# Reordering SBUF buffers so that a 576-byte bias table stands behind the matmul operands (fp32r decoder stack)

### Which function is being tuned?

```python
def _L1_attn_ref(x, wq, wk, wv, wo):          # H=32, KV=8, HD=128
    q = (x @ wq).reshape(B, T, H, HD).transpose(0, 2, 1, 3)
    k = (x @ wk).reshape(B, T, KV, HD).transpose(0, 2, 1, 3)
    v = (x @ wv).reshape(B, T, KV, HD).transpose(0, 2, 1, 3)
    q = q * cos + _rotate_half(q) * sin
    k = k * cos + _rotate_half(k) * sin
    k, v = jnp.repeat(k, rep, axis=1), jnp.repeat(v, rep, axis=1)
    scores = jnp.einsum('bhtd,bhsd->bhts', q, k) * (1.0 / np.sqrt(HD))
    scores = jnp.where(mask, scores, -jnp.inf)
    att = jax.nn.softmax(scores, axis=-1)
    out = jnp.einsum('bhts,bhsd->bhtd', att, v)
    return out.transpose(0, 2, 1, 3).reshape(B, T, H * HD) @ wo

def _L1_xattn_ref(query, kv, Wq, bq, Wkv, bkv, Wo, bo):   # same heads, keys from kv, biases
    q = (query @ Wq + bq).reshape(B, L, NKV, G, HDIM)
    k_, v_ = jnp.split(kv @ Wkv + bkv, 2, axis=-1)
    ...
    scores = jnp.einsum('blkgd,bmkd->bkglm', q, k_) * scale
    o = jnp.einsum('bkglm,bmkd->blkgd', jax.nn.softmax(scores, axis=-1), v)
    return o.reshape(B, L, NHEAD * HDIM) @ Wo + bo

x = _layernorm(x + _L0_attn_ref(...));  x = _layernorm(x + _L0_xattn_ref(...))
x = _layernorm(x + _L0_ffn_ref(...));   x = _layernorm(x + _L1_attn_ref(...))
x = _layernorm(x + _L1_xattn_ref(...)); x = _layernorm(x + _L1_ffn_ref(...))
```

### What does the change do?

Only the order of allocation changes. `tbias` (576 bytes = 512 + 64) moves from behind `wol` to behind `row`, and `cst` (the constants, 2,912 bytes, with the identity matrix that the transposes use in its first 512 bytes) moves ahead of `kvm` (4,352 bytes = 8 x 512 + 256). So qT, KT, VT, Vh, Vl, prob, sm, m1, m2, PTh, PTl, OTh and OTl all move down by 576 bytes in each partition, cst by 576 + 4,352 bytes, and the other small tables as far as the order says. x, xTh, xTl, cTh, cTl, raw, wth, wtl, woh and wol stay where they are. Taken from the start of x, every buffer from qT to OTl lay 64 bytes past a multiple of 512 and now lies on one; cst lay 320 bytes past one and now lies on one; kvm lay 64 past and now lies 352 past. No instruction is added, removed or moved.

```diff
@@ -75,7 +75,6 @@
         raw = sb("raw", [P, RING, D])
         wth, wtl = sb("wth", [P, WT], F32R), sb("wtl", [P, WT], F32R)
         woh, wol = sb("woh", [P, WO], F32R), sb("wol", [P, WO], F32R)
-        tbias = sb("tbias", [P, SLOTS * 8])
         qT = sb("qT", [P, REP, TOK])
         KT = sb("KT", [P, TOK])
         VT = sb("VT", [P, 2, HALF])
@@ -85,9 +84,10 @@
         m1, m2 = sb("m1", [P, 2, D]), sb("m2", [P, 2, D])
         PTh, PTl = sb("PTh", [P, D], F32R), sb("PTl", [P, D], F32R)
         OTh, OTl = sb("OTh", [P, D], F32R), sb("OTl", [P, D], F32R)
+        cst = sb("cst", [P, CONSTS])
         kvm = sb("kvm", [P, B, P + XH])
-        cst = sb("cst", [P, CONSTS])
         row = sb("row", [P, D + NE])
+        tbias = sb("tbias", [P, SLOTS * 8])
         stats = sb("stats", [P, B, 6])
         mv = sb("mv", [P, B, 2])
         vare = sb("vare", [P, B])
```

### Where does the old version spend its time?

How to read it: one execution, slowest core, us unless ns; L and a number is a source line. 1 busy time by engine, 2 the same in 40 slices (tenths; PEclk the granted TensorE clock), 3 DMA queues, 4 the chain that set the end, 5 groups by cost and what they waited for, 6 DMA issues and landing times.

```text
span 1400.4 us, 20362 instructions
## 1 busy us (share of the span) xinstructions
PE 1351.3 (96%) x6832; PEld 1115.5 (80%) x6832; DVE 820.8 (59%) x1525; ACT 605.7 (43%) x1745; POOL 447.8 (32%) x379
## 2 busy tenths in 40 slices
PE   7879999999999999999989999999999999999988
PEld 6666788888888888888877888888888888888766
DVE  4475876868686877687775434343434343434656
ACT  6451343434343434334354545354545454545420
POOL 4542343424353434344333312121212122221210
PEclk9989999999999999999999999999999999999999
DMA  6110010202010101011110201010101010111001
GB/s 216 23 46 24 23 54 8 60 15 60 15 52 22 52 22 45 30 37 37 38 38 0 61 16 60 15 60 15 52 22 52 22 52 22 45 30 46 23 1 60
DMA packets 30417, 55.15 MB, mean 39 GB/s; under 512 B 3504, under 2 KB 3760, under 8 KB 30384
## 3 DMA queue, kind: packets, MB, share of 16 engines
q1 hardware_dynamic: 30096, 54.20, 12.5%
q10 hardware_dynamic: 288, 0.52, 0.2%
HBM read 52.62 MB, written 2.10 MB: 39 GB/s over the span
## 4 chain that ended last, share of the span: by engine, by line
PE 76%; DVE 16%; issue 5%; ACT 2%; POOL 1%; DMA 0%; SPq 0%; DVEq 0%; ACTq 0%; POOLq 0%
PE ps L202 22%; PE ps L206 21%; PE ps L205 21%; PE ps L585 7%; PE ps L566 4%; DVE m L760 3%; DVE wol L197 2%; DVE OTl L789 1%; ACT prob L697 1%; DVE m L756 1%; DVE x L301 1%; DVE stats L264 1%; DVE x L795 1%; DVE nmax L807 1%; DVE xTl L241 1%
## 5 line engine op out<-in xcount | busy, mean ns | idle before, releaser
L885 POOL TENSOR_TENSOR prob<-prob,rsum 128x512 f32<-128x512 f32 x128 | 133.3, 1041 | 564.6 <-DVE rsum L813 564.6
L202 PE MATMUL ps<-xTh,wtl 128*128 128x512 f32 x680 | 280.1, 412 | 2.6 <-DVE xTl L241 1.6
L206 PE MATMUL ps<-xTh,wth 128*128 128x512 f32 x680 | 268.1, 394 | 0.0
L205 PE MATMUL ps<-xTl,wth 128*128 128x512 f32 x680 | 267.1, 393 | 0.0
L795 DVE TENSOR_TENSOR x<-ps,x 128x512 f32<-128x512 f32 x128 | 88.2, 689 | 270.3 <-PE ps L206 269.4
L202 PE MATMUL ps<-woh,OTl 128*128 128x512 f32 x528 | 211.5, 400 | 8.4 <-DVE OTl L789 7.9
L206 PE MATMUL ps<-woh,OTh 128*128 128x512 f32 x528 | 208.8, 395 | 0.0
L205 PE MATMUL ps<-wol,OTh 128*128 128x512 f32 x528 | 208.8, 395 | 0.0
L741 ACT ACTIVATE OTh<-ps 128x512 fp32r<-128x512 f32 x128 | 76.2, 595 | 274.0 <-PE ps L206 273.9
L185 POOL TENSOR_TENSOR wtl<-raw,wth 128x512 fp32r<-128x512 f32 x108 | 143.5, 1330 | 73.4 <-ACT wth L179 73.4
L206 PEld LDWEIGHTS ps<-xTh,wth 128*128 128x128 f32 x680 | 127.4, 187 | 30.2 <-issue 0.8
(11 more groups left out here) (174 smaller groups left out, 2149.5 us busy)
## 6 DMA issues: line engine op xcount, KB each, us to landing
raw<-in_w_tile SPq DMA_DIRECT2D x108, 256.0 KB, 2.7
raw<-in_w_out SPq DMA_DIRECT2D x72, 256.0 KB, 2.6
qT<-in_ctx SPq DMA_DIRECT2D x8, 256.0 KB, 5.9
x<-in_x SPq DMA_DIRECT2D x8, 256.0 KB, 6.0
out<-x SPq DMA_DIRECT2D x8, 256.0 KB, 2.5
row<-in_rows ACTq DMA_DIRECT2D x2, 256.0 KB, 4.0
cst<-in_consts SPq DMA_DIRECT2D x1, 300.0 KB, 4.5
row<-in_rows SPq DMA_DIRECT2D x1, 256.0 KB, 5.4
```

The source lines that it names most:

```text
L202: mm = pe.matmul(o, wl, xh, start=first, stop=False)
L205: pe.matmul(o, wh, xl, start=False, stop=False)
L206: return pe.matmul(o, wh, xh, start=False, stop=last)
L885: pool.tensor_tensor(four(prob[:, n, :]), four(prob[:, n, :]), rsum[:, n, :].unsqueeze(2).to_broadcast([P, 4, P]), ALU.mult).then_inc(sf.p ...
```

### What were the times without the change?

| | us |
|---|---|
| median of 3 runs | 1402.11 |
| lowest, highest | 1397.73, 1403.56 |
| span of the profiled execution | 1400.4 |
| PE busy (matmul) | 1351.3 (96%) |
| PEld busy (weight load, overlaps PE) | 1115.5 (80%) |
| DVE, ACT, POOL busy | 820.8, 605.7, 447.8 |

### Did it help?

The kernel now needs 0.56% less time.

The kernel after takes 1393.57 us in the median of 5 runs (1392.49 to 1394.94), against 1402.11 us before: a ratio of 0.9944 with a 95% interval of 0.9930 to 0.9957, or some 8 us less. The profiled execution has a span of 1390.1 us, 10.3 us less than that of before. The instructions of every engine are the same, in the same order.

What follows compares the result with a forecast made beforehand. The prediction took TensorE to bound the kernel. Alignment in the value step was worth 0 to -1.2 us and other engines' gains nothing, below the spread of times, so it forecast no change: 1401.5 us, range 1396 to 1406 us.

Steps and rivals of the forecast that it cites:

- TensorE bounds the kernel: Whole kernel: TensorE's matmuls are busy for 1351.3 of 1400.4 us, and it holds 76% of the chain that ended last.
- The change acts only through the cost of access at another address: Whole kernel: no instruction is added or removed, so only the cost of one access at another address can differ.
- Operands 64 bytes off cost at most 3 ns a matmul: 512-column products: xTh against wth, aligned, takes 393 ns; PTh against Vh, both 64 bytes off, 396 ns.
- The price was multiplied by 384 matmuls: Value step, three products: 3 x 128 x 3 ns gives at most 1.2 us from alignment.
- 128-column matmuls might all carry a hidden price, 1379 us: Three 128-column rows, 233.9 us: 10% off would save 23.4 us; chance of faster by over 0.5% is 0.07.
- an operand off the grid is not the dearer one: Transposes with the off-grid identity: reading x, on a multiple, takes 286 ns; reading prob, also off, 274 ns.

### Why the forecast of no change was wrong

The main cause: the change removes 8.5 us because the output projection's 1,584 matmuls of 512 columns follow each other at 227 ns instead of 233 ns, once its weights (the slices of OTh and OTl) no longer lie 64 bytes off the grid. The grid means the addresses at a multiple of 512 bytes from x, where woh and wol, which the projection moves, lie in both kernels. (48 of the 1,584 are matmuls of the routed part with the same operands.) The projection's three groups went from 629.1 to 620.0 us of TensorE time, 9.1 of the 10.3 us by which the profiled span fell. Moving OTh and OTl alone onto that grid, with all else as before, took 1390.42 us (ratio 0.9920, 0.9904 to 0.9937); pushing them alone 64 bytes off it, with all else as after, took 1401.56 us (1.0004). Each ratio in this part is to the kernel before timed beside that run, whose median lay between 1400.72 and 1402.11 us. The routed part's groups that move woh and wol against PTh and PTl show the same for other weights: 395 ns for wol with PTh wherever PTh was off the grid, 389 or 390 ns where it was on, whatever the place of OTh and OTl.

- **TensorE bounds the kernel.** Right. Its busy time and the span both fell by 10.3 us. A price of a few ns on a matmul goes straight into the time here, because the matmuls run back to back; nothing else has to move.
- **The change acts only through the cost of access at another address.** Right, and the instructions are the same on every engine. But the address itself was the wrong thing to ask about. Moving every buffer by 64 bytes together, which puts OTh and OTl at the same remainder as in the slow kernel, took 1392.06 us (0.9941), as fast as the change. Moving all by 384 bytes, to true multiples of 512, took 1394.10 us (0.9946). The places of the buffers relative to each other decide. The change was described by distances from x; in the compiled program x and the operands lie 128 bytes past multiples of 512.
- **Operands 64 bytes off cost at most 3 ns a matmul.** This step failed, in two ways. The clean case was taken to be the projection of x (xTh against wth, 393 ns), with 396 ns for PTh against Vh, of the value product (probabilities by values), as the one that is off. But 393 ns is not a clean figure: after the change that product still takes 393 ns, while the value product and the projection of OTh stand at 390. The x product, on the grid all along, has intervals of 231 and of 235 to 237 ns beside those of 226 to 228 (after the change, from the start of xTh against wtl to the next), so it hid half of the price; why it has them was not found. Then the value product had both its operands off by the same 64 bytes, while the output projection had its weights off and its moving operand on. With both of the projection's operands off by 64 the kernel took 1398.02 us (0.9973), and with the weights alone off 1401.56 us (1.0004): a pair that is off together is not a fair sample of a pair that is off apart.
- **The price was multiplied by 384 matmuls (the value product), which gave at most 1.2 us.** This is the larger miss: the sum left out the output projection. The value product itself gave 1.0 us. The 1,584 matmuls of the output projection also read a buffer that the change moves, and their rows stood in the profile of before at 400, 395 and 395 ns. Beside 391 ns for PTl against Vh and 389 ns for cTl against wth in the same trace, the 395 ns were there to be seen as 4 to 6 ns dearer. 1,584 x 6 ns is 9.5 us, which would have put the forecast at 1392.6 us, below its range of 1396 to 1406 us.
- **128-column matmuls might all carry a hidden price, 1379 us.** That rival did not come true: scores and the transposes of prob went from 275 and 274 ns to 274 and 274 ns, although all of their operands moved. For the transposes even the distance between the two changed, from 256 bytes off a multiple of 512 to none. The transposes of x took 286 ns before and after, with the identity off the grid and on it, so their 12 ns above the others, from which the prediction took that an operand off the grid is not the dearer one, say nothing on alignment. Most of the gain is in the 512-column matmuls whose weights moved.

What stays open is the exact rule. With OTh and OTl 32 bytes off, the kernel took 1401.13 us (1.0003), as with 64. With only the moving operand (woh and wol) 64 bytes off it took 1399.38 us (0.9987): 4.4 us of the 9.1 came back in the projection and 1.8 us were added in the value product. With both off by 64 it took 1398.02 us. So equal offsets of the projection's two operands do not restore the 227 ns. With OTh 256 bytes off and OTl 128 bytes off it took 1397.16 us (0.9973): matmuls with OTh as weights, one after another, started 227 ns apart, those into and out of OTl 232 to 234. But the slow ones were also those that moved woh and the fast ones those that moved wol, so it is not shown that 256 bytes are harmless.

Part of it is shown: where a product's own operands stayed in place (cTh moved against wth) and only the weights of the next matmul (OTl) moved, the time from start to start was 226.7 ns on the grid, 235.0 ns at 32 bytes off it and 232.5 ns at 128. That fits reads of one matmul's moving operand and of the next one's weights that get in each other's way at some distances, but no run shows the reads themselves, nor excludes reads and writes of the other engines. And a multiple of 512 is not the rule: that same interval was 225.8 ns with the weights 64 bytes off, and the x product, all on the grid, has intervals of 235 ns.

Of the remaining 1.2 us between the two profiled executions the value product accounts for 1.0 us, which was not isolated. Its row of 396 ns fell to 390 when its operands came onto the grid in the change, stayed at 397 when only OTh and OTl did, and was at 396 when only OTh and OTl, which are not its own, were 64 bytes off. So this part depends on its own place and on that of its neighbours.

The Trainium skill, "SBUF — State Buffer", section "Operand start alignment", says that an operand has to start at a multiple of its element size, and that this is "about legality, not speed". The runs agree that a legal address promises no speed: all places tried here are multiples of 32 bytes and legal, and among them the same instructions took from 1390.42 to 1401.56 us.

### What carries over to other kernels?

Where TensorE runs back to back, try an order in which all large matmul buffers lie at multiples of 512 bytes from each other, with odd-sized tables behind them, and time it. In this kernel no order tried was faster beyond its interval, the absolute address made no difference, and the whole effect was 0.6%. It is no guarantee: the x product lay so all along and still has dearer intervals. To judge such a change beforehand, list every group of matmuls that reads a moved buffer, multiply by its count, and compare each with the cheapest group of the same form in the trace, not with a single other group. Start-to-start times from the timeline show a price of 6 ns (227 against 233) that the durations, which overlap, show less plainly.

### What did the runs show of the hardware that was not expected?

- A legal shift of the projection's weights by 32 or 64 bytes against the other buffers makes its 512-column fp32r matmuls 2.6% dearer (233 against 227 ns from start to start), while their weight loads keep their 188 ns.
- The price depends on relative places, not addresses: 227 ns with the matmul operands all at 0, at 128 or at 192 bytes past a multiple of 512.
- It is not one rule for all pairs: with OTl 64 bytes off, a matmul that moves cTh is followed by the one with OTl as weights after 225.8 ns, while inside the projection the intervals rise to 233 ns.
- It can show on a neighbour: the matmul of PTh against Vh rose from 390 to 396 ns when only the weights of the projection (OTh and OTl) were moved by 64 bytes, but only to 391 ns when they were moved by 32.
